# MLP weights landed in the buffers of their low parts, and the order of ScalarE's work in an attention slot

### Which function is being tuned?

```python
# block 0: 16 heads of 32
x = x + attention(layernorm(x), mask=shared) @ w_ao + b_ao
x = x + attention(q=layernorm(x), kv=ctx, mask=per_batch) @ w_co + b_co
x = x + gelu(layernorm(x) @ w1 + b1) @ w2 + b2      # w1: 512 x 2048, w2: 2048 x 512
# block 1: grouped-query attention, 32 query heads of 16, 8 key heads
out = layernorm(x + gqa(q=x, kv=ctx, mask=added) @ Wo + bo)
```

### Which lines change?

The MLP's weights get one buffer for each 512 columns of w1 and each 256 rows of w2, of 1 MB and 512 KB. A transfer lands the raw weight in the bytes that later hold the low part, without a ring and without waits. Before the first batch ScalarE and VectorE split only the first two quarters of w1; the other two quarters and the eight pieces of w2 are split between the tiles of the first batch, and TensorE waits for each piece by itself. The working tiles `lin` and `act_in` get buffers of their own. In all attention stages ScalarE's `evacuate` moves from the first place in a slot to the place behind the exponentials.

```diff
 (both attention programs, ScalarE)
             for t in range(NU if attend else TAIL):
-                for u, ub in unit_at(t, LAG, b, attend, finish):
-                    evacuate(u, ub)
                 for j, p in evacuated_at(t, b, project, attend):
...
                 if attend:
                     exponentials(t, b)
+                for u, ub in unit_at(t, LAG, b, attend, finish):
+                    evacuate(u, ub)
...
 (MLP)
+        high, low = (nc.alloc_sbuf_tensor_at(f"mlp_{n}_{part}", [P, rows, D], F32R, offset=at_byte + i * size)
+                     for i, part in enumerate(("hi", "lo")))
+        raw = nc.alloc_sbuf_tensor_at(f"mlp_{n}_raw", [P, rows, D], F32, offset=at_byte + size)
...
+    def splits_beside(n):
+
+        if n < 2:
+            return [("w1", n + 2)]
+        return [("w2", m) for m in ([n - 2] if n < PAIRS else range(PAIRS - 2, PAIRS))]
...
 (SyncE)
-        load_chunks(sp, chunks, ring, s, 0, KT)
+        load_w1(0)
         for dst, src in ((b1_col[:, :], b1.rearrange("(j p) -> p j", p=P)), (b2_row[:, :], row_of(b2, D))):
             sp.dma_start(dst, src, allow_slow_non_contiguous=True).then_inc(s.const_in, 16)
-        load_chunks(sp, chunks, ring, s, KT, None)
+        for g in range(1, WG):
+            load_w1(g)
+        for n in range(PAIRS):
+            sp.dma_start(w2_parts[n][2][:, :, :], w2[2 * n * P:2 * (n + 1) * P, :].rearrange("(k p) n -> p k n", p=P)
+                         ).then_inc(s.w2_in[n], 16)
...
 (ScalarE; VectorE likewise with split_low, behind gelu(n - 1))
                     if n >= 1:
                         tanh(n - 1, b)
+                    if isinstance(b[0], int) and b == (0, 0):
+                        for kind, i in splits_beside(n):
+                            split_high(act, kind, i)
             if not work:
-                high_chunks(nc, act, chunks, ring, s, 0, KT)
+                split_high(act, "w1", 0)
             if prepare:
                 for i in range(2):
                     turn_high(i, p)
             if not work:
-                high_chunks(nc, act, chunks, ring, s, KT, None)
-                act.wait_ge(s.w_split, len(chunks))
+                split_high(act, "w1", 1)
...
 (TensorE)
             if isinstance(b[0], int) and b == (0, 0) and n % 2 == 0:
-                pe.wait_ge(s.w_split, KT * (n // 2 + 1))
+                pe.wait_ge(s.w_split, split_w1(n // 2))
...
             if n == 0:
                 wait(pe, s.out_added, at(b, TOK))
-                pe.wait_ge(s.w_split, len(chunks))
+            if isinstance(b[0], int) and b == (0, 0):
+                pe.wait_ge(s.w_split, split_w2(n))
```

More of the change, by code:

```diff
@@ L1354, in step @@
             for t in range(NU if attend else TAIL):
-                for u, ub in unit_at(t, LAG, b, attend, finish):
-                    if not small or u % 2 == 0:
-                        evacuate(u, ub)
                 for j, p in evacuated_at(t, b, project, attend):
@@ L1365, in step @@
                     exponentials(t, b)
+                for u, ub in unit_at(t, LAG, b, attend, finish):
+                    if not small or u % 2 == 0:
+                        evacuate(u, ub)
                 if first_stage and attend and not finish and t == NU - 1:
@@ L1776, in sb, with weight @@
         return ctx.enter_context(nc.sbuf_tensor(f"mlp_{n}", shape, dt))
-    w1_hi, w1_lo = sb("w1_hi", [P, KT, F], F32R), sb("w1_lo", [P, KT, F], F32R)
-    w2_hi, w2_lo = sb("w2_hi", [P, FT, D], F32R), sb("w2_lo", [P, FT, D], F32R)
+    WG = F // D
+    at_byte = (nc.sbuf_base + 63) // 64 * 64
+    def weight(n, rows):
+        nonlocal at_byte
+        size = 4 * rows * D
+        high, low = (nc.alloc_sbuf_tensor_at(f"mlp_{n}_{part}", [P, rows, D], F32R, offset=at_byte + i * size)
+                     for i, part in enumerate(("hi", "lo")))
+        raw = nc.alloc_sbuf_tensor_at(f"mlp_{n}_raw", [P, rows, D], F32, offset=at_byte + size)
+        at_byte += 2 * size
+        return high, low, raw
+    w1_parts = [weight(f"w1_{g}", KT) for g in range(WG)]
+    w2_parts = [weight(f"w2_{n}", 2) for n in range(PAIRS)]
+    fence = sb("weights", [P, (at_byte - nc.sbuf_base) // 4])
     xn = sb("xn", [P, TOK, D])
     xt_hi, xt_lo = sb("xt_hi", [P, KT, TOKENS], F32R), sb("xt_lo", [P, KT, TOKENS], F32R)
-    ring = sb("ring", [P, MLP_STAGED, 2 * TOKENS])
-    lin, act_in = ring[:, 0:2, :], ring[:, 2:4, :]
+    lin, act_in = sb("lin", [P, 2, 2 * TOKENS]), sb("act_in", [P, 2, 2 * TOKENS])
     hid_hi, hid_lo = sb("hid_hi", [P, HELD, 2 * TOKENS], F32R), sb("hid_lo", [P, HELD, 2 * TOKENS], F32R)
@@ L1791, in mlp_stage, with split_w1, split_w2, split_high @@
         x_biased out_added stats_done""",
-                   w_in=[ctx.enter_context(nc.semaphore(f"mlp_w_in{i}")) for i in range(MLP_STAGED)])
-    chunks = [c for n in range(0, F, 512) for c in chunks_of(w1[:, n:n + 512], w1_hi, w1_lo, D, n)]
-    chunks += list(chunks_of(w2, w2_hi, w2_lo, F, 0, 0.5))
+                   w1_in=[ctx.enter_context(nc.semaphore(f"mlp_w1_in{i}")) for i in range(WG)],
+                   w2_in=[ctx.enter_context(nc.semaphore(f"mlp_w2_in{i}")) for i in range(PAIRS)])
     AHEAD = 3
+    def split_w1(g):
+        return KT * (g + 1)
+    def split_w2(n):
+        return KT * WG + 2 * (n + 1)
+    def splits_beside(n):
+        if n < 2:
+            return [("w1", n + 2)]
+        return [("w2", m) for m in ([n - 2] if n < PAIRS else range(PAIRS - 2, PAIRS))]
+    def split_high(act, kind, i):
+        high, _, raw = (w1_parts if kind == "w1" else w2_parts)[i]
+        act.wait_ge((s.w1_in if kind == "w1" else s.w2_in)[i], 16)
+        for k in range(KT if kind == "w1" else 2):
+            nc.scalar.activation(high[:, k, :], raw[:, k, :], ACT.Copy,
+                                 scale=1.0 if kind == "w1" else 0.5).then_inc(s.w_high, 1)
+    def split_low(dve, kind, i):
+        high, low, raw = (w1_parts if kind == "w1" else w2_parts)[i]
+        rows = KT if kind == "w1" else 2
+        end = split_w1(i) if kind == "w1" else split_w2(i)
+        for k in range(rows):
+            dve.wait_ge(s.w_high, end - rows + k + 1)
+            nc.vector.scalar_tensor_tensor(out=low[:, k, :], in0=raw[:, k, :], scalar=1.0 if kind == "w1" else 0.5,
+                                           in1=high[:, k, :].bitcast(F32), op0=ALU.mult,
+                                           op1=ALU.subtract).then_inc(s.w_split, 1)
     block = ctx.enter_context(nc.Block())
@@ L1811, in _, with load_w1 @@
             sp.dma_start(dst[:, :], row_of(src, D)).then_inc(s.norm_in, 16)
-        load_chunks(sp, chunks, ring, s, 0, KT)
+        def load_w1(g):
+            sp.dma_start(w1_parts[g][2][:, :, :], w1[:, g * D:(g + 1) * D].rearrange("(k p) n -> p k n", p=P)
+                         ).then_inc(s.w1_in[g], 16)
+        load_w1(0)
         for dst, src in ((b1_col[:, :], b1.rearrange("(j p) -> p j", p=P)), (b2_row[:, :], row_of(b2, D))):
             sp.dma_start(dst, src, allow_slow_non_contiguous=True).then_inc(s.const_in, 16)
-        load_chunks(sp, chunks, ring, s, KT, None)
+        for g in range(1, WG):
[3 more added lines that the diff above has]
+                         ).then_inc(s.w2_in[n], 16)
     @block.gpsimd
@@ L1880, in hidden @@
             if isinstance(b[0], int) and b == (0, 0) and n % 2 == 0:
-                pe.wait_ge(s.w_split, KT * (n // 2 + 1))
+                pe.wait_ge(s.w_split, split_w1(n // 2))
+            w1_hi, w1_lo, _ = w1_parts[n // 2]
             for m in range(2):
-                c = (2 * n + m) * P
+                c = (2 * (n % 2) + m) * P
                 for k in range(KT):
@@ L1893, in out_part @@
                 wait(pe, s.out_added, at(b, TOK))
-                pe.wait_ge(s.w_split, len(chunks))
+            if isinstance(b[0], int) and b == (0, 0):
+                pe.wait_ge(s.w_split, split_w2(n))
+            w2_hi, w2_lo, _ = w2_parts[n]
             for t in range(TOK):
@@ L1899, in out_part @@
                     ins = passes(nc, out_bank[t][:, :], (hid_hi[:, n % HELD, c:c + P], hid_lo[:, n % HELD, c:c + P]),
-                                 (w2_hi[:, k, :], w2_lo[:, k, :]), k == 0, k == FT - 1)
+                                 (w2_hi[:, m, :], w2_lo[:, m, :]), k == 0, k == FT - 1)
             ins.then_inc(s.part_done, 1)
@@ L1972, in step @@
             if not work:
-                low_chunks(nc, dve, chunks, ring, s, 0, KT)
+                split_low(dve, "w1", 0)
             if work:
@@ L1979, in step @@
                         gelu(n - 1, b)
+                    if isinstance(b[0], int) and b == (0, 0):
+                        for kind, i in splits_beside(n):
+                            split_low(dve, kind, i)
             if prepare:
@@ L1986, in step @@
             if not work:
-                low_chunks(nc, dve, chunks, ring, s, KT, None)
+                split_low(dve, "w1", 1)
             if work:
```

### What did one profiled run look like?

The page is one execution under the profiler, slowest core; times in us unless marked ns, Lnnn a source line. Parts: engine busy times, 40 slices in busy tenths (PEclk is TensorE's granted clock), DMA queues, the critical chain, the costliest instruction groups (busy, mean ns, idle before and its releaser), DMA issues. The chain is left out here.

```text
span 1765.1 us, 37123 instructions
## 1 busy us (share of the span) xinstructions
PE 1511.4 (86%) x11072; PEld 1277.4 (72%) x11072; DVE 1319.6 (75%) x4152; ACT 1057.5 (60%) x3201; POOL 692.1 (39%) x643
## 2 busy tenths in 40 slices
PE   3699899978898888885499999999489989889986
PEld 3577777766777777763399999998467777667764
DVE  4788889978788888883766666665367887888786
ACT  2566666766566666662533433333278777878784
POOL 2444444534444444441100000000256565656674
PEclk9799999989999999987699999999689999999999
DMA  6422222343322333321400000000422312222220
GB/s 204 120 66 73 71 72 75 87 145 85 98 70 80 84 83 87 87 57 50 159 1 1 1 0 0 0 0 1 130 67 69 85 47 73 76 66 65 78 58 25
DMA packets 120205, 118.87 MB, mean 67 GB/s; under 512 B 25824, under 2 KB 100448, under 8 KB 120032
## 3 DMA queue, kind: packets, MB, share of 16 engines
q1 hardware_dynamic: 119264, 115.25, 23.5%
q0 software_dynamic: 768, 1.57, 0.3%
HBM read 40.19 MB, written 4.19 MB: 25 GB/s over the span
## 5 line engine op out<-in xcount | busy, mean ns | idle before, releaser
L502 POOL TENSOR_TENSOR prob<-prob,inv 128x512 f32<-128x512 f32 x256 | 286.5, 1119 | 418.0 <-DVE inv L844 418.0
L1282 POOL TENSOR_TENSOR gqa_prob<-gqa_prob,gqa_inv 128x512 f32<-128x512 f32 x256 | 271.8, 1073 | 203.0 <-DVE gqa_inv L1655 202.3
L564 ACT ACTIVATE prob<-prob,neg_max 128x256 f32<-128x256 f32 x512 | 256.0, 503 | 148.1 <-DVE neg_max L861 147.6
L1337 ACT ACTIVATE gqa_prob<-gqa_prob,gqa_neg_max 128x256 f32<-128x256 f32 x512 | 254.7, 501 | 57.0 <-DVE gqa_neg_max L1664 56.7
L861 DVE CUSTOM_DVE_ANT_0 prob<-prob,offset 128x256 f32<-128x256 f32 x512 | 227.5, 481 | 46.5 <-DVE prob L852 46.0
L1664 DVE CUSTOM_DVE_ANT_0 gqa_prob<-bank,gqa_masks 128x256 f32<-128x256 f32 x512 | 194.2, 415 | 33.0 <-PE bank L1433 29.7
L557 ACT ACTIVATE prob_t<-bank 128x512 f32<-128x512 f32 x256 | 150.0, 586 | 91.4 <-PE bank L663 91.3
L1858 ACT ACTIVATE mlp_ring<-bank,mlp_b_col 128x256 f32<-128x256 f32 x128 | 60.8, 475 | 209.8 <-DVE mlp_hid_lo L1949 119.9
L92 PE MATMUL bank<-xt_hi,w_hi 128*128 128x256 f32 x512 | 151.8, 296 | 40.0 <-DVE xt_lo L817 32.3
L852 DVE TENSOR_TENSOR prob<-bank,masks 128x512 f32<-128x512 f32 x256 | 173.2, 677 | 16.4 <-PE bank L653 10.8
L663 PE MATMUL bank<-ident,prob 128*128 128x128 f32 x1024 | 163.7, 285 | 22.8 <-POOL prob L502 15.5
(11 more groups left out here) (143 smaller groups left out, 4153.7 us busy)
## 6 DMA issues: line engine op xcount, KB each, us to landing
k_stack<-part_hi SPq DMA_DIRECT2D x256, 64.0 KB, 2.0
q_stack<-part_hi SPq DMA_DIRECT2D x240, 64.0 KB, 2.0
k_stack<-part_lo SPq DMA_DIRECT2D x128, 64.0 KB, 2.0
mlp_ring<-in_L_xattn_w SPq DMA_DIRECT2D x32, 256.0 KB, 4.1
gqa_q_stack<-gqa_part_hi SPq DMA_DIRECT2D x128, 64.0 KB, 2.0
q_stack<-part_lo SPq DMA_DIRECT2D x120, 64.0 KB, 2.0
x<-in_x SPq DMA_DIRECT2D x8, 512.0 KB, 7.6
xn<-in_ctx SPq DMA_DIRECT2D x16, 256.0 KB, 3.2
```

Source lines behind the costliest of these rows:

```text
L502: nc.gpsimd.tensor_tensor(pr, pr, inv[:, u % PROBS, :].rearrange("p (t a) -> p t a", a=1) .broadcast_to([P, TOK, TOKENS]), ALU.mult).then_ ...
L564: ins = nc.scalar.activation(pr, pr, ACT.Exp, bias=neg_max[:, u % PROBS, h:h + 1], scale=-1.0, accum_out=sums[:, u % PROBS, h:h + 1])
L1282: nc.gpsimd.tensor_tensor(pr, pr, inv[:, u % PROBS, :].rearrange("p (t a) -> p t a", a=1) .broadcast_to([P, TOK, TOKENS]), ALU.mult).then_ ...
L1337: ins = nc.scalar.activation(pr, pr, ACT.Exp, bias=neg_max[:, u % PROBS, h:h + 1], scale=-1.0, accum_out=sums[:, u % PROBS, h:h + 1])
```

### How long did it take before?

| quantity | value |
|---|---|
| time, median of 3 runs | 1768.05 us (1764.29 to 1770.0) |
| profiled execution | 1766.94 us |
| its span | 1765.1 us |
| mean granted clock of TensorE | 0.936 of full speed |
| PE (TensorE matmuls) busy | 1511.4 us, 86% |
| DVE (VectorE) busy | 1319.6 us, 75% |
| ACT (ScalarE) busy | 1057.5 us, 60% |
| POOL (GpSimd) busy | 692.1 us, 39% |
| PE busy, 845 to 865 us | 13.23 of 20 us |
| PE busy, 865 to 885 us | 6.46 of 20 us |
| PE busy, 885 to 935 us | 50.00 of 50 us |
| first matmul of the MLP's first product | starts at 844.55 us |

### What was predicted before the run?

The prediction took the weights' path, through program order of splits, to bound the MLP's start, and most of ScalarE's attention waits as off the path. 1768 - 16 (MLP) - 3 (attention) = 1749 us, between 1735 and 1759.

### What happened to the run time?

Faster: a run takes 1.8% less time than it did.

The changed kernel takes 1735.62 us (median of 4 runs, 1735.05 to 1738.45) against 1767.39 us before (median of 4 runs, one more than in the table of the page before): a ratio of 0.9824, 95% interval 0.9805 to 0.9844, or 31.8 us less. The profiled execution's span fell from 1765.1 to 1733.8 us, by 31.3 us; the mean granted clock of TensorE rose from 0.936 to 0.945 of full speed.

What follows compares the result with a forecast made beforehand.

Steps and rivals of the forecast that it cites:

- Direction and time: Whole kernel: faster with chance 0.90, within 0.3% with 0.06, slower with 0.04; time 1749 us.
- The MLP: 16 us: MLP's start: with only eight splits ahead, some 4 of TensorE's 20.3 us idle before w2 matmuls remain; 16 us gained.
- Attention: 3 us: Attention slots: exponentials no longer stand behind late transpositions, most ScalarE waits are off the path; 3 us gained, uncertain by 8.
- The way to slower: Attention slots: late evacuations hold TensorE about 1.1 us in one slot of ten, 55 us lost, giving 1807 us; slower 0.04.

### Why was the prediction right in its range and wrong in its terms?

The main cause of the 31.8 us is in block 0's attention: ScalarE's high parts of projections, above all those of q and k, stood in program order behind an evacuation that waited for TensorE's transposition, and VectorE, with masks and maxima behind it, waited for them. With block 0's reorder alone the kernel took 1740.7 us against 1767.0. With the evacuations behind all high parts but still ahead of the exponentials the whole gain stayed (1731.9 us); with the q and k projections' high parts put back behind the evacuation it was mostly gone (1758.5 us), and VectorE's wait for them was 41.6 us, as before the change (42.1), where it is 15.6 after. Not all of block 0's 28.0 us is this wait: 5.4 us came in its first six batches, where the wait did not change, and no run shows which of the other high parts brought them.

- *Direction and time.* Faster was forecast at 1749 us, between 1735 and 1759. It came out at 1735.62, inside the range at its very edge. The 19 us forecast were 31.8. That the range held is in part luck: attention in block 0 gave 25 us more than its 3, more than three times the uncertainty stated for it, and the MLP with 7 us less and the last stage with 5.8 us lost took some of it back.
- *The MLP: 16 us, by order and not by transfers.* The mechanism was right: the first bias pass no longer stands behind all 32 splits, and the first matmul with w2 comes 20.5 us behind the first hidden matmul, where it came 34.0. The term was mis-sized. It took some 4 of 20.3 us of wait ahead of the matmuls with w2 to remain; these matmuls still wait 9.8 us, all of it for low parts of w2 that stand in VectorE's order behind other tiles' work. Of the 13.5 us some 3 are given back by the end of the first batch (its residual add comes 60.1 us behind the first hidden matmul, 70.7 before), and the first hidden matmul itself comes 1.3 us later behind block 0's last add. Measured: 9.2 us between the two traces, 6.5 to 9.2 over all kernels, and 6.5 us by the medians of two kernels that differ by the streamed weights alone (1740.7 and 1734.2 us). The first transfer is now 1 MB in one piece ahead of the biases, and ScalarE's first split starts 18.1 to 18.7 us behind block 0's last add in the five kernels with streamed weights, 16.9 and 17.2 in the two without. This fits the 1.3 us; the size of the first transfer was not tested by itself.
- *Attention: 3 us, uncertain by some 8.* This is the step that failed. From the waits between 350 and 640 us it weighed ScalarE's wait for transpositions (44.6 us) against that for maxima (40.3), took the exponentials for what is freed, and called most of it off the path. Exponentials were indeed off the path: with the evacuations ahead of them again the time was 1731.9 us. But the slot holds a third kind of work, the high parts, and the evacuation stood ahead of these too. Their consumer is VectorE, which was busy 640.7 of the stage's 783 us and for whose maxima ScalarE waited 143.0. In the same 290 us VectorE's wait for projections' high parts was 23.3 us in ten waits, the fourth longest in total, and was passed over. Measured: 28.0 us in block 0.
- *The way to slower: evacuations so late that TensorE's transpositions wait.* It is real and small. Such waits of TensorE grew from 7.1 to 33.8 us in block 0, and the order with evacuations ahead of the exponentials, where they are 7.7 us, ends block 0 another 2.6 us earlier by one trace each. In the grouped-query stage they grew from 0.8 to 28.6 us while TensorE's wait for maxima ahead of the scores fell from 26.2 to 5.2.
- *The grouped-query stage.* It was not forecast apart. It took 5.8 us longer in the trace after. That is not put down to the new order: with the old order put back the whole kernel took 1734.2 us, not told apart from 1735.6, and with the stage's program untouched it was already 4.0 us longer behind the faster block 0. What makes the same program take 521.9 or 525.8 us stays open; the four runs of the kernel before spread over 5.7 us by themselves.

### What carries over to other kernels?

An instruction that waits can cost what all the work behind it in its engine's program order is worth to its consumers. So before moving one, list everything behind it in the slot and look up who waits for each of these pieces, and whether that engine has slack. Put first what feeds the busiest engine and is ready, and put last what waits longest and has the most slots of slack. A move that frees one wait creates others; the order between them can be found by moving one kind of work at a time.

### What did the runs show of the hardware that was not expected?

VectorE's row maxima of 128x256 elements, which read two SBUF operands, took 0.42 us as a rule (the median in block 0) and up to 1.5 us while GpSimd's add to the residual ran: the one at 698.88 before the change ended at 700.35, just behind the add that ran from 697.39 to 700.07. There were 16 maxima of over 0.8 us in block 0 before, and 10 after, 6.6 us less of VectorE's time; in the kernel with the q and k high parts put back behind the evacuation there were 17. In most cross-attention batches the meeting went away after the change. That is 1.05 us of VectorE's time in each batch that gained some 3 us; what it is worth to the kernel was not tested by itself. The Trainium skill, page "SBUF — State Buffer", section "SBUF: two separate sides", says that a VectorE instruction with two SBUF inputs and a GpSimd instruction that reads SBUF take turns at a shared pair of ports for the whole instruction. The trace agrees: the maximum ends just behind the add, while the mask multiply, which reads PSUM and SBUF, took 0.68 us beside the same add.

In that batch TensorE waited 2.20 us behind the stretched maximum. The wait was followed by 4.4 us at a mean granted clock of 0.63, a mixture of its two levels of 1.2 and 2.4 GHz; ahead of the wait it was 1.00, and so it was at the same place after the change, behind waits of 1.12 and 0.54 us. Over block 0's attention 14.1 us less idle time of TensorE came with 13.9 us less time for the same matmuls, at a mean granted clock of 0.95 instead of 0.93.
